# Fourth layer of a four-layer network: values by blocks of 128 queries in four column groups

### What is the reference?

```python
# x: (8, 32, 32, 192) float32; four layers, each x = x + layer(groupnorm(x)):
# attention with rope, selective scan, attention with relative positions, neighbourhood attention (below)
def _L3_conv_ref(x, w_qkv, w_out):
    D_HEAD, KERNEL = 16, 7
    ...
    qkv = (x @ w_qkv).reshape(B, H, W, 3, nh, e)          # nh = 12 heads, e = 16
    q = q * e ** (-0.5)
    ih, iw = _neigh_idx(H, K), _neigh_idx(W, K)           # 7 x 7 neighbours, clipped at the border
    kg = k[:, :, ih[:, :, None, None], iw[None, None, :, :], :]
    scores = jnp.einsum('nhije,nhiajbe->nhijab', q, kg)
    attn = jax.nn.softmax(scores.reshape(B, nh, H, W, K * K), axis=-1)
    ...
    o = jnp.einsum('nhijab,nhiajbe->nhije', attn, vg)
    return o @ w_out
```

### What was edited?

A step's values are now taken by blocks of 128 queries. Block b goes to column group b % 4, at columns 128 * (b // 4), for even and odd key tiles alike, so the group itself holds the whole sum. A key tile has three blocks: two tiles make six matmuls of 128 columns where there were two or three of 128 to 384. One ScalarE copy of 128 x 256 takes the sums out. A head is collected by one transfer of the denominators and four of the channels, where it was two and two. The rows of the denominators come in another order, which `spread` follows.

```diff
@@ spread
-                last = nc.tensor.matmul(out[0:CP, t * P:(t + 1) * P], m.sel[:, t, :], m.rdn[c][:],
+                row = NT // QT * (t % QT) + t // QT if L == "D" else t
+                last = nc.tensor.matmul(out[0:CP, t * P:(t + 1) * P], m.sel[:, row, :], m.rdn[c][:],
                                         start=True, stop=True)
@@ attn_tensor
-    def seen_by(parity, f):
-        return [t for t in range(parity, NT, 2) if queries[t][0] < (f + 1) * HF and sum(queries[t]) > f * HF]
+    def seen_by(b):
+        return [t for t in range(NT) if queries[t][0] <= b * P < sum(queries[t])]
+
+    def blocks_of(i):
+        even, odd = [[(t, b) for b in range(queries[t][0] // P, sum(queries[t]) // P)] for t in (2 * i, 2 * i + 1)]
+        return even + odd[2:] + odd[:2]
@@ values
-            pt = m.pt[unit % PTB][:, parity * nq:(parity + 1) * nq]
-            for f in range(NHF):
-                lo, hi = max(q0, f * HF), min(q0 + nq, (f + 1) * HF)
-                if lo < hi:
-                    g, tiles = 2 * parity + f, seen_by(parity, f)
-                    last = nc.tensor.matmul(m.px[32 * g:32 * g + 32, h % 2, lo - f * HF:hi - f * HF],
-                                            m.vo[:, t, VW * h:VW * h + VC], pt[:, lo - q0:hi - q0],
-                                            start=t == tiles[0], stop=t == tiles[-1], skip_group_check=True)
+        if L == "D":
+            for t, b in blocks_of(i):
+                q0, nq = queries[t]
+                at, g, tiles = t % 2 * nq + b * P - q0, b % QT, seen_by(b)
+                last = nc.tensor.matmul(m.px[32 * g:32 * g + 32, h % 2, b // QT * P:(b // QT + 1) * P],
+                                        m.vo[:, t, VW * h:VW * h + VC], m.pt[unit % PTB][:, at:at + P],
+                                        start=t == tiles[0], stop=t == tiles[-1], skip_group_check=True)
+            last.then_inc(s.pt_used, 1)
+            return
@@ attn_scalar, outputs
-        if L != "D":
-            if h >= 2:
-                act.wait_ge(*collected(m, L, h - 2))
-            nc.scalar.activation(m.os[h % 2][:], m.px[:, h % 2, 0:QF], ACT.Copy).then_inc(s.os, 1)
-            return
         if h >= 2:
-            act.wait_ge(s.os, h - 1)
-        nc.scalar.activation(m.odd[h % 2][:], m.px[64:P, h % 2, :], ACT.Copy).then_inc(s.odd, 1)
+            act.wait_ge(*collected(m, L, h - 2))
+        nc.scalar.activation(m.os[h % 2][:], m.px[:, h % 2, 0:QF], ACT.Copy).then_inc(s.os, 1)
@@ attn_vector
-    def outputs(h):
-        dve.wait_ge(s.odd, h + 1)
-        if h >= 2:
-            dve.wait_ge(*collected(m, L, h - 2))
-        nc.vector.tensor_tensor(m.sum[h % 2][:], m.px[0:64, h % 2, :], m.odd[h % 2][:], ALU.add).then_inc(s.os, 1)
@@ collect
-    for f in range(NHF):
-        total_row = m.sum[h % 2][32 * f + HD:32 * f + HD + 1, :].rearrange("r (t n) -> r t n", t=NT // 2)
-        rows = slice(NT * i + NT // 2 * f, NT * i + NT // 2 * (f + 1))
-        eng.dma_start(m.dn[c][rows, :], total_row).then_inc(landed, 16)
-    for f in range(NHF):
-        o = m.sum[h % 2][32 * f:32 * f + HD, :]
-        eng.dma_start(m.oc[HD * i:HD * (i + 1), c, f * HF:(f + 1) * HF], o).then_inc(landed, 16)
+    eng.dma_start(m.dn[c][NT * i:NT * (i + 1), :],
+                 m.os[h % 2][HD::32, :].rearrange("q (t n) -> q t n", n=P)).then_inc(landed, 16)
+    for q in range(QT):
+        o, oc = m.os[h % 2][32 * q:32 * q + HD, :], m.oc[HD * i:HD * (i + 1), c, :]
+        if L == "D":
+            eng.dma_start(oc.rearrange("p (t q n) -> p t q n", q=QT, n=P)[:, :, q, :],
+                          o.rearrange("p (t n) -> p t n", n=P)).then_inc(landed, 16)
+        else:
+            eng.dma_start(oc[:, q * QF:(q + 1) * QF], o).then_inc(landed, 16)
```

More of the change, by code:

```diff
@@ L78 @@
 COPIES = (((0, 0), (0, 2), (1, 1)), ((0, 0), (0, 1), (1, 2)))
-OUT_IN = {"A": 16 * (1 + QT), "C": 16 * (1 + QT), "D": 16 * 2 * NHF}
+OUT_IN = 16 * (1 + QT)
 EARLY_MAXIMA = 2
@@ L172, in __init__ @@
         self.pt_used = sem(f"{L}_pt_used")
-        self.odd = sem(f"{L}_odd")
         self.os = sem(f"{L}_os")
@@ L317, in allocate @@
         m.pt = [sb(attn, f"pt{i}", [P, N]) for i in range(PTB)]
[L318 to L321, removed]
+        m.os = [sb(attn, f"os{i}", [P, QF]) for i in range(2)]
         m.oc = sb(attn, "oc", [CP, NC, N])
@@ L555, in collected_before @@
 def collected_before(L):
-    return sum(OUT_IN[K] for K in ATTN[1:ATTN.index(L)]) * NH
+    return OUT_IN * NH * (ATTN.index(L) - 1)
 def collected(m, L, h):
     if L == "A":
-        return m.h.o_in[h % 2], OUT_IN[L] * (h // 2 + 1)
-    return m.h.o_in_pool, collected_before(L) + OUT_IN[L] * (h + 1)
+        return m.h.o_in[h % 2], OUT_IN * (h // 2 + 1)
+    return m.h.o_in_pool, collected_before(L) + OUT_IN * (h + 1)
 def relatives(L, n):
@@ L841, in values @@
                 pe.wait_ge(s.nm, h + 1)
-        for parity in range(2):
-            t = 2 * i + parity
-            q0, nq = queries[t]
-            if L != "D":
[L846 to L851, removed]
-            pt = m.pt[unit % PTB][:, parity * nq:(parity + 1) * nq]
-            for f in range(NHF):
-                lo, hi = max(q0, f * HF), min(q0 + nq, (f + 1) * HF)
-                if lo < hi:
-                    g, tiles = 2 * parity + f, seen_by(parity, f)
-                    last = nc.tensor.matmul(m.px[32 * g:32 * g + 32, h % 2, lo - f * HF:hi - f * HF],
-                                            m.vo[:, t, VW * h:VW * h + VC], pt[:, lo - q0:hi - q0],
-                                            start=t == tiles[0], stop=t == tiles[-1], skip_group_check=True)
-        last.then_inc(s.pt_used, 1 if L == "D" else 2)
+        if L == "D":
[7 more added lines that the diff above has]
+            return
+        for t in (2 * i, 2 * i + 1):
+            pt, v = m.pt[(unit - 1 + t % 2) % PTB], m.vo[:, t, VW * h:VW * h + VC]
+            for q in range(QT):
+                last = nc.tensor.matmul(m.px[32 * q:32 * q + 32, h % 2, 0:QF], v,
+                                        pt[:, q * QF:(q + 1) * QF], start=t == 0, stop=t == NT - 1,
+                                        skip_group_check=True)
+        last.then_inc(s.pt_used, 2)
     for n in steps_in(plan):
@@ L1207, in attn_vector @@
             negated(n // steps - 1)
-        g = n - lead
-        if L == "D" and g % steps == 2 and steps < g <= total + 2:
-            outputs(g // steps - 1)
 def collect(nc, eng, m, L, h):
@@ L1218, in collect @@
     if L != "A" and (L, h) != ("C", 0):
-        eng.wait_ge(landed, collected_before(L) + OUT_IN[L] * h)
+        eng.wait_ge(landed, collected_before(L) + OUT_IN * h)
     eng.wait_ge(s.os, h + 1)
[L1221 to L1227, removed]
-    for f in range(NHF):
-        total_row = m.sum[h % 2][32 * f + HD:32 * f + HD + 1, :].rearrange("r (t n) -> r t n", t=NT // 2)
-        rows = slice(NT * i + NT // 2 * f, NT * i + NT // 2 * (f + 1))
-        eng.dma_start(m.dn[c][rows, :], total_row).then_inc(landed, 16)
-    for f in range(NHF):
-        o = m.sum[h % 2][32 * f:32 * f + HD, :]
-        eng.dma_start(m.oc[HD * i:HD * (i + 1), c, f * HF:(f + 1) * HF], o).then_inc(landed, 16)
+    eng.dma_start(m.dn[c][NT * i:NT * (i + 1), :],
+                 m.os[h % 2][HD::32, :].rearrange("q (t n) -> q t n", n=P)).then_inc(landed, 16)
+    for q in range(QT):
+        o, oc = m.os[h % 2][32 * q:32 * q + HD, :], m.oc[HD * i:HD * (i + 1), c, :]
[4 more added lines that the diff above has]
+            eng.dma_start(oc[:, q * QF:(q + 1) * QF], o).then_inc(landed, 16)
 def attn_pool(nc, pool, m, L):
```

### What did one profiled run look like?

One profiled execution on the slowest core, in us unless ns is written; L12 is line 12 of the kernel. 1 busy time (PEld: TensorE's weight loads), 2 busy tenths in 40 slices (PEclk: granted clock), 3 DMA queues, 4 the chain that ended last, 5 costly groups with the idle time before them and its releaser, 6 DMA issues.

```text
span 980.0 us, 12074 instructions; the slowest of 8 cores (971.6 to 980.0 us)
## 1 busy us (share of the span) xinstructions
PE 834.2 (85%) x4686; PEld 430.0 (44%) x4686; DVE 608.9 (62%) x579; ACT 422.6 (43%) x718; POOL 226.6 (23%) x197
## 2 busy tenths in 40 slices
PE   6779999999956576784788589999999999778898
PEld 2445555544323222222213356666666643433443
DVE  3776777732748898899965386666666604344542
ACT  1316776762235343343212315555546550235551
POOL 3000009300006476584621000111211111002231
PEclk8959999999985788796899759999999999969989
DMA  4361222000015455454541450101100002431201
GB/s 101 118 190 33 71 76 67 24 7 7 0 51 125 124 124 140 120 123 125 131 74 40 161 187 25 32 29 47 38 29 29 5 8 45 146 128 59 63 25 38
DMA packets 29160, 72.60 MB, mean 74 GB/s; under 512 B 7632, under 2 KB 10744, under 8 KB 29104
## 3 DMA queue, kind: packets, MB, share of 16 engines
q1 hardware_dynamic: 25008, 68.53, 25.3%
q0 software_dynamic: 3456, 1.68, 0.8%
q10 hardware_dynamic: 640, 1.62, 0.5%
HBM read 48.00 MB, written 18.87 MB: 68 GB/s over the span
## 4 chain that ended last, share of the span: by engine, by line
PE 32%; DMA 9%; DVE 5%; ACT 2%; issue 1%; POOL 1%; SPq 1%; ACTq 0%; DVEq 0%; POOLq 0%
PE ring L818 7%; PE ring L788 5%; PE px L848 5%; PE ring L823 4%; DMA oc<-os 3%; PE ring L765 3%; DMA ks<-qk_split 3%; PE px L857 2%; PE ring L732 1%; DVE mx L1126 1%; PE px L1394 1%; DMA dts<-dt_rows 1%; PE ring L675 1%; PE ring L725 1%; POOL dn L1231 1%
## 5 line engine op out<-in xcount | busy, mean ns | idle before, releaser
L1126 DVE TENSOR_REDUCE mx<-ring 128x1 f32<-128x1024 f32 (+1 forms) x240 | 265.5, 1139 | 134.9 <-PE ring L788 134.5
L991 ACT ACTIVATE pt<-ring 128x512 f32<-128x512 f32 (+1 forms) x480 | 249.8, 571 | 153.4 <-PE ring L818 86.2
L818 PE MATMUL ring<-qs,ks 114*128 114x512 f32 (+1 forms) x480 | 186.1, 433 | 13.1 <-DMA qs<-nm 7.0
L788 PE MATMUL ring<-ks,qs 112*128 112x512 f32 (+1 forms) x480 | 153.7, 436 | 24.5 <-issue 12.5
L1707 POOL TENSOR_TENSOR hc<-hs,crep 128x1024 f32<-128x1024 f32 x47 | 114.5, 2440 | 195.1 <-DVE hs L1655 188.8
L1380 PE MATMUL ring<-duh,spread 96*128 96x512 f32 x192 | 79.2, 548 | 74.0 <-DVE hs L1655 68.0
L788 PEld LDWEIGHTS ring<-ks,qs 112*128 112x128 f32 x480 | 93.9, 212 | 79.5 <-issue 37.3
L1655 DVE TENSOR_TENSOR_SCAN hs<-dts,ring 128x1024 f32<-128x1024 f32 x48 | 109.7, 2286 | 28.9 <-ACT dts L1536 26.7
L818 PEld LDWEIGHTS ring<-qs,ks 114*128 114x128 f32 x480 | 87.8, 194 | 88.5 <-ACT pt L991 61.9
L848 PE MATMUL px<-pt,vo 128*32 128x256 f32 x1536 | 103.6, 387 | 0.0
L1380 PEld LDWEIGHTS ring<-duh,spread 96*128 96x128 f32 x192 | 43.2, 244 | 133.7 <-DVE hs L1655 102.2
(11 more groups left out here) (179 smaller groups left out, 779.0 us busy)
## 6 DMA issues: line engine op xcount, KB each, us to landing
dts<-dt_rows SPq DMA_DIRECT2D x48, 512.0 KB
qk_split<-hi SPq DMA_DIRECT2D x24, 384.0 KB, 4.8
qs<-qk_split SPq DMA_DIRECT2D x36, 192.0 KB
ks<-qk_split SPq DMA_DIRECT2D x36, 192.0 KB
qk_split<-lo SPq DMA_DIRECT2D x12, 384.0 KB, 9.7
qb<-q_parts SPq DMA_DIRECT2D x12, 192.0 KB
dt_rows<-xn ACTq DMA_DIRECT2D x4, 384.0 KB, 3.0
q_parts<-part SPq DMA_DIRECT2D x2, 576.0 KB, 5.7
```

Of the source, the lines that this page charges most:

```text
L788: last = nc.tensor.matmul(out[:, f * HF:f * HF + nk], qs[0:ROW_M, t * P:(t + 1) * P], ks[0:ROW_M, k0:k0 + nk], start=True, stop=True)
L818: last = nc.tensor.matmul(m.wps[:, f, 0:nq], ks[0:ROWS, t * P:(t + 1) * P], qs[0:ROWS, q0:q0 + nq], start=True, stop=L != "C")
L991: nc.scalar.activation(m.pt[g % PTB][:, f * nq:(f + 1) * nq], m.wps[:, f, 0:nq], ACT.Exp, scale=1.0 if L == "C" else HD ** -0.5).then_inc( ...
L1126: nc.vector.tensor_reduce(out, ps, AX.X, ALU.max).then_inc(s.mx_used, 1)
```

### How long did it take before?

| what | value |
|---|---|
| three executions | 980.72, 986.54, 979.86 us; median 980.72 us |
| the profiled execution | 981.83 us, span 980.0 us on the slowest core |
| granted TensorE clock of the cores | 0.888 to 0.895 |
| busy in the span | PE 834.2 us (85%), DVE 608.9 us (62%), ACT 422.6 us (43%) |
| fourth layer, first scores to last weights of head 12 | about 858.7 to 958.5 us of the span |
| value matmuls of the fourth layer (line 857) | 240 records, 43.3 us in all |

### Did it help?

About level: a run takes 0.42% less time than it did.

| | median | executions | ratio to before, 95% interval |
|---|---|---|---|
| before | 981.17 us | 977.98 to 986.54, 20 | |
| changed | 977.37 us | 974.27 to 1000.42, 20 | 0.9958, 0.9941 to 0.9976 |

A forecast was written before the change was run, and what follows sets the result against it. The prediction took TensorE as full in the fourth layer once its inputs are there. Minus 1, minus 0.9 plus 0.5, plus 1 us came near zero; leaning slightly faster, it forecast 979.5 us, range 972 to 986.

The forecast's parts named there:

- the full 0.2 us a step: Fourth layer's value matmuls: shorter streams alone would cut 0.77 us to about 0.55 us, almost 10 us over 48 steps.
- the number of pairs of weight load and matmul: Fourth layer's values: 12 pairs a step at 62 ns take 0.75 us against 0.77, saving about 1 us over 48 steps.
- what heads lose to their loads: Fourth layer: an unpriced deduction, for the loads of heads, from the almost 10 us that shorter value matmuls could save.
- the collection of a head: Fourth layer's transfers of a head's sums: five in a row, each 0.5 us longer, starting 1.3 us earlier, add about 1 us.
- the sum of halves: Fourth layer: ScalarE copy plus 0.67 us VectorE sum become one half-size copy, saving about 0.9 us at the layer's end.
- a fifth transfer: Collecting a head in the fourth layer: five GpSimd transfers for four, counted as 0.5 us against the change.

### Why the time stayed close to before although each step got a fifth of a microsecond shorter

The main cause. The shorter value matmuls give the full 0.2 us a step, but in the part of the layer where heads are still being loaded most of that gain is given back, partly as longer waits for the loads and more as matmuls at the lower clock. "The stretch of the loads" runs here from the layer's first weights matmul (the transposed scores) to the spread of the first six heads' reciprocals. With the loads of heads 4 to 11 left out in both kernels the changed one was 8.9 us faster; with the loads it is 4 us faster. In the stretch of the loads the difference was 4.7 us without them and 0.8 us with them: the loads cost the kernel before 9.0 us there, 6.2 us of it waits, and the changed one 12.9 us, 7.8 us of it waits. So 1.6 of the 3.9 us lost are waits and 2.3 us mostly steps that took longer, at a granted clock of 0.846 for 0.925. When the value matmuls of the changed kernel were padded back to 0.78 us a step and all else was kept, the kernel took 976.39 us, a ratio to before of 0.9936 (0.9912 to 0.9960) where the changed kernel has 0.9958 (0.9941 to 0.9976). The shortening of the value matmuls is thus, as the kernel stands, worth nothing that could be measured.

The forecast of 979.5 us, within 1% of before, was right in the time and wrong in its working. Point by point:

- The prediction had a step's values go from 0.77 to 0.75 us only, because it took the number of pairs of weight load and matmul to set the pace, at 62 ns a pair read from the third layer. This step failed. The values now take 0.57 us from their start to the next matmul, though a step has 12 pairs. Columns alone explain it. Matmuls that only keep TensorE busy, with 512 columns a record, follow each other every 0.43 us (14 such records took 6.25 us and 12 took 5.39 us), so 128 columns are 0.107 us; the busiest group has four such records, 0.43 us, and the 0.14 us that remain are what before had too, 0.77 us less two records of 384 columns, 0.64 us. Padded to six records in the busiest group, 20 pairs a step, they took 0.78 us, again 0.64 and 0.14. The 62 ns a pair of the third layer were the columns of its own matmuls, four records of 256 columns in each group, 0.85 us of the 1.00, and no pace of the pairs. The Trainium skill, "TensorEngine Tiling (Array Packing)", section "Instruction Overhead", puts the floor at the time of about 60 columns a matmul on this chip; these have 128, and the trace agrees that the columns still count.
- It said that the full 0.2 us a step would be almost 10 us, less what heads lose to their loads, and gave that loss no price. 48 x 0.2 us is 9.6 us. A load is issued when the last weights matmul of the head four before it has released the buffer, and shorter steps do not shorten the load: it takes 7.97 us before and 8.47 us in the changed kernel in the two rows below, from the slowest cores' chains. Four steps lie between the release and the scores that need the load, 6.4 us before and 5.6 us now, so by this count each wait would grow by 0.8 us, 4.8 us over the six loads of the stretch (an estimate). It was 1.6 us. Most cores of the changed kernel waited only at every second head, which fits that the load of the next head is already under way during a wait.

```profile
875.13 7.97 DMA ks<-qk_split
```

```profile
877.79 8.47 DMA ks<-qk_split
```

- The clock was no term of the sum at all. In the stretch of the loads it was 0.925 before and 0.846 in the changed kernel, 0.954 with the padded values and 0.95 in both kernels without loads. Of the 30 steps of that stretch 7.4 a core ran over their pace by more than 0.5 us in the changed kernel, 2.5 before and 1.1 with the padded values. Two more matmuls ahead of each wait for a load, only to keep TensorE busy, brought the clock back to 0.936, and still the stretch fell only from 61.9 to 60.5 us: they took 5.1 us there themselves for 4.6 us less of waiting, and the reciprocal then waited for the collection of the sixth head on all eight cores. What the shorter steps would give at the full clock, with the loads in place, no run shows. The closest are single cores: at a clock near 0.9 the changed kernel needed 58.4 and 58.5 us for the stretch, the kernel before 64.6 and 64.8 us. The Trainium skill, "TensorE: Matmul & The Clock Gate", section "HAM oscillation — how this bites in real kernels", tells of a kernel whose short bursts between waits for transfers start each time at the lower clock. The trace agrees: after 3.10 us of waiting the weights matmuls took 0.84 us for 0.52.
- It had the collection of a head cost half a microsecond more each time and add about 1 us at the reciprocal. The one of the sixth head took 7.7 us for 7.3 us on the slowest cores, but nothing was added there: five cores waited at the first reciprocal before, two in the changed kernel and none with the padded values, whose steps are as long as before. That the sums are copied out earlier fits this, but was not tested alone.
- It had the sum of halves, which goes, count only at the end of the layer, about 0.9 us, less 0.5 us for a fifth transfer. Right in kind and near in size: from the start of the last values to the last reciprocal it was 6.12 us before and 5.51 us after on the slowest cores, 0.6 us less.
- Not foreseen: from that reciprocal to the end of the layer it was 9.1 us before and 7.4 us after on the same two cores, because the last projection ran at the full clock, 3.67 us for 5.37 us. It did so on six of the eight cores of the changed kernel and on none before. With one more matmul to keep TensorE busy ahead of that reciprocal in the kernel before, and nothing else changed, the projection took 3.67 us as well, and the stretch from the last weights matmul to the last residual took 18.6 us on every core, where it had been 20.3 to 21.9 us. In the times that kernel had 0.9984 (0.9963 to 1.0005), which is not told from no change.

So where the 4.5 us of the traces come from: 0.8 us in the stretch of the loads, 1.2 us from there to the last weights matmul, where shorter steps count (25.5 to 25.7 us before and 23.2 to 23.9 us after on the cores that kept the full clock), and 2.4 us at the end, of which 0.6 us is the copy and most of the rest the clock of the projection. The predicted 979.5 us was near the measured 977.37 us by luck, as two errors met: a gain of 9.6 us that was put at 1, and a loss to loads and clock that had no term in the sum.

What stays open: why the padded kernel holds its clock through waits that cost the changed one half of it was not taken apart further. It streams 384 columns a step in each busy group over four groups, where before had two or three groups at work and the changed kernel has 256 columns; the runs show the outcome and not which of these the throttle answers to. How much of the loss is due to the loads themselves and how much to collections that run beside them was not measured either, since leaving out the loads may relieve both.

### What carries over to other kernels?

Before a gain of TensorE is multiplied by the number of steps, look at what each wait is for and when its clock starts: a load that is issued on a buffer's release takes as long as before, so shorter steps between release and need turn in part into waiting, and only steps behind the last load can pay in full. Then look at the granted clock of the stretch, since shorter steps between such waits can run at the lower clock, as they did here on 7.4 of 30 steps. To find the pace of small matmuls, check first whether the row that one measures it on is not simply bound by its columns.

### What did the runs show of the hardware?

- Twelve pairs of a 32-column weight load and a 128-column fp32 record over four column groups take 0.57 us from their start to the next matmul, or 36 ns a pair once the 0.14 us behind the last are taken off, which is just the time of the four records of the busiest group. Two records in a row for the same group did not hold up those of the other groups behind them.
- More work in each step made a stretch shorter: with values padded from 0.57 to 0.78 us the stretch from the first weights to the first spread took 59.1 us for 61.9 us, at a granted clock of 0.954 for 0.846.
- Two matmuls ahead of each of eight waits for a load, only to keep TensorE busy, moved the lower clock rather than removing it: from 0.846 to 0.936 in the first stretch, from 0.911 to 0.848 in the second.
